# Where ScalarE's side jobs stand in the self-attention loop of a twelve-block decoder kernel

## The chip, the cores and the metric

The kernel runs on one core of one Trainium2 chip. The metric is the device time of one launch in microseconds. The kernel before took 6675.73 us, the median of three runs (6670.41 to 6685.69).

## The reference

Twelve residual blocks run on x, 16 sequences of 100 tokens and 128 features, float32, each on a layer normalisation of x:

```python
for layer in range(4):
    x = x + self_attention(norm(x))    # blocks 0, 1, 2, 3
    x = x + cross_attention(norm(x), ctx)
    x = x + feed_forward(norm(x))
```

The diff touches self-attention alone. All four have 16 heads, with head width 8 for queries and keys. Blocks 0, 1 and 3 are causal, with values of width 8; block 0 scales its values by a gate and blocks 0 and 3 have biases. Block 2 is a differential attention, with two softmaxes, values of width 16 and a root mean square over each head's result:

```python
att1 = softmax(einsum('bhtd,bhsd->bhts', q1, k1) * scale)
att2 = softmax(einsum('bhtd,bhsd->bhts', q2, k2) * scale)
y = einsum('bhts,bhse->bhte', att1 - lam * att2, v)
y = y * rsqrt(mean(y * y, axis=-1, keepdims=True) + RMS_EPS) * subln_w
y = y * (1.0 - LAMBDA_INIT)
return y.transpose(0, 2, 1, 3).reshape(B, T, 2 * C) @ c_w.T
```

## The kernel before

Each engine has its own program, written out by hand, and the engines meet only in counting semaphores: `then_inc` raises one when an instruction is complete, `wait_ge` holds the issuing engine until it is there, and `sem_inc(…, -1)` takes it back. Every engine runs its program in order, so the order of the calls in each program is the schedule. SP loads and reloads the stacked queries and keys; POOL only clears two tiles at the start of a self-attention.

A self-attention first projects queries and keys, then runs a loop of units, `all_units(nsm, unit)`. In blocks 0, 1 and 3 (`nsm=1`, "stages" 0, 1 and 3 below) there are 4 units of 4 sequences each; in block 2 (`nsm=2`, stage 2) there are 8 units of 2 sequences, each with both softmaxes. A unit has 8 steps k, and a step treats 8 of the 16 heads for one sequence (and one softmax). The main work of a step, by engine:

- TensorE: `turn(k)` transposes the probabilities of step k (line 2575), when `probs_ready` says that Exp(k) is complete and `probsT_ready` that the transposes of step k-1 have been copied; then `scores(k+2)` (lines 2562, 2563), `values(k-1)` (line 2591), and at some steps one side job at the end.
- VectorE: `shift(k)` takes each head's maximum off (lines 1673, 1674), at some steps `normalise`, and `update` once in a unit. In stage 2, step 2 also has `finish` for the unit before: it sums squares, signals `rms_sum`, waits for `rms_root`, and normalises (lines 1698 to 1705).
- ScalarE: Exp(k) of the shifted scores (line 1157), and the two copies of turn(k) out of PSUM (line 1169).

The side jobs on TensorE stand at fixed steps: `value_rows` (lines 2546, 2547), the value projection for the next unit, at the steps `VALUES_AT = {1: (0, 1, 2, 6), 2: (0, 1)}`; `features` (line 2604), which transposes the result of the unit before, at `TURNS_AT = {1: (3,), 2: (3, 4)}`; and `project` (line 2613) at step 5. ScalarE copies the result of the first two out of PSUM bank 6 (lines 1128 and 1136): each copy waits for TensorE's job (`proj_full`, `y_turned`), and `own` has ScalarE wait for the copy's own completion before it goes on. The last unit has no value rows and the first no features. In stage 2, ScalarE also runs `root` at step 2 (line 1143): Sqrt for VectorE's `finish`, which needs another function table than Exp does, so that a table load goes ahead of it and another ahead of the next Exp.

TensorE's unit, which the diff does not touch, is this:

```python
for k in range(8):
    turn(k, first and k == 0)
    if k < 6:
        scores(k + 2, par)
    ...
    if k > 0:
        values(k - 1, par)
    ...
    if k in VALUES_AT[nsm] and not last:
        value_rows(u + 1, VALUES_AT[nsm].index(k))
    if not first and k in TURNS_AT[nsm]:
        features(1 - par, k - TURNS_AT[nsm][0])
```

In ScalarE's unit of the kernel before, the copy of the side job of step k-1 (`sides(k - 1, …)`) stands between Exp(k) and the two copies of turn(k), and `root` between Exp(2) and that.

Of the kernel before, what the change touches and what calls it, by code (L numbers as in the profile page):

```python
# [350 lines left out]
def build(nc, dram, where, out):  # L351
# [16 lines left out]
    def W(stage, name):  # L368
        rows, at, cols = where[stage][name]
        return packed[stage][0:rows, at:at + cols]  # L370
# [31 lines left out]
    def shared(shape, dt=F32):  # L402

        n = math.prod(shape[1:])
        words = {F32: n, F32R: n, BF16: -(-n // 2), U8: -(-n // 4)}[dt]
        v = arena[0:shape[0], filled[0]:filled[0] + words]
        filled[0] += words
        assert filled[0] <= ARENA, filled
        if dt != F32:
            v = v.bitcast(dt)[:, 0:n]  # L410
        if len(shape) == 3:
            v = v.rearrange("p (a b) -> p a b", b=shape[2])
        return v
# [4 lines left out]
    gate = shared([S, B])  # L418
# [46 lines left out]
    u = [shared([C + 1, HEADS, S]) for i in range(2)]  # L465
# [93 lines left out]
    def bank(n, cols=GT, rows=128, at=0):  # L559
        return ps[0:rows, n, at:at + cols]  # L560

    def group(t, g):
        return t[:, GB * g:GB * g + GB, :]

    def eps_col(i):
        return eps[:, i:i + 1]

    def bs(v):
        return v.rearrange("p (b t) -> p b t", t=S)
# [30 lines left out]
    VALUES_AT = {1: (0, 1, 2, 6), 2: (0, 1)}  # L600
    TURNS_AT = {1: (3,), 2: (3, 4)}

    def all_units(nsm, unit):

        for u in range(4 * nsm):
            unit(u, u % 2, u == 0, u == 4 * nsm - 1)
# [449 lines left out]
    def _(act):  # L1056
# [11 lines left out]
        def self_attention(n):  # L1068
            cfg = SELF[SA[n]]
            nsm, vw = cfg["nsm"], cfg["vw"]  # L1070

            def own(ins):
                ins.then_inc(s.act_done, 1)
                act.wait_ge(s.act_done, 1)
                act.sem_inc(s.act_done, -1)

            if cfg.get("diff"):
                act.wait_ge(s.bn_var, 1)
                act.sem_inc(s.bn_var, -1)
                nc.scalar.activation(col[:, 2:3], col[:, 2:3], ACT.Sqrt, bias=eps_col(0)).then_inc(s.bn_dev, 1)  # L1080
                act.wait_ge(s.lam_sum, 1)
                act.sem_inc(s.lam_sum, -1)
                nc.scalar.activation(col[0:S, 4:6], col[0:S, 4:6], ACT.Exp).then_inc(s.lam_exp, 1)
            act.wait_ge(s.stage_act, 1)
            act.sem_inc(s.stage_act, -1)

            def heads(to, m, g):
                act.wait_ge(s.proj_full, 1)
                act.sem_inc(s.proj_full, -1)
                of = bs(bank(4 * (m % 2) + g))  # L1090
                if cfg["bias"]:
                    own(nc.scalar.activation(group(to, g), of, ACT.Identity, bias=W(SA[n], "bqk")[:, m:m + 1]))
                else:
                    own(nc.scalar.activation(group(to, g), of, ACT.Copy))

            for m in range(2 * nsm):
                if m > 1 and m % 2 == 0:
                    act.wait_ge(s.staging_free, 1)
                    act.sem_inc(s.staging_free, -1)
                if cfg.get("unit"):  # L1100
                    for g in range(NG):
                        if m > 0:
                            act.wait_ge(s.unit_done, 1)
                            act.sem_inc(s.unit_done, -1)
                        heads(mid, m, g)
                        nc.scalar.activation(group(squares, g), group(mid, g), ACT.Square).then_inc(s.head_sq, 1)
                    for g in range(NG):
                        act.wait_ge(s.head_norm, 1)
                        act.sem_inc(s.head_norm, -1)
                        nc.scalar.activation(group(deviation, g), bs(bank(4 * (m % 2) + g)), ACT.Sqrt).then_inc(s.head_dev, 1)  # L1110
                else:
                    for g in range(NG):
                        heads(staged[m % 2][0].bitcast(F32R), m, g)
                        act.sem_inc(s.heads_hi, 1)
            if cfg.get("gate"):
                act.wait_ge(s.gate_logits, 1)
                act.sem_inc(s.gate_logits, -1)
                nc.scalar.activation(gate[:, :], bank(5, B, S), ACT.Exp, scale=-1.0).then_inc(s.gate_exp, 1)
                act.wait_ge(s.gate_clipped, 1)
                act.sem_inc(s.gate_clipped, -1)  # L1120

            def value_rows(par, i, b):
                act.wait_ge(s.proj_full, 1)
                act.sem_inc(s.proj_full, -1)
                w = 16 * (vw + 1)
                v = vaug[:, par, w * i:w * i + w].rearrange("p (h w) -> p h w", w=vw + 1)[:, :, 0:vw]
                of = bank(6, 16 * vw, S).rearrange("p (h w) -> p h w", w=vw)
                own(nc.scalar.activation(v, of, ACT.Copy, scale=gate[:, b:b + 1] if cfg.get("gate") else 1.0))
                act.sem_inc(s.proj_free, 1)
                act.sem_inc(s.v_ready, 1)  # L1130

            def features(c):
                act.wait_ge(s.y_turned, 1)
                act.sem_inc(s.y_turned, -1)
                at = slice(GT // nsm * c, GT // nsm * (c + 1))
                own(nc.scalar.activation(y_feat[:, at], bank(6, GT // nsm), ACT.Copy))
                act.sem_inc(s.proj_free, 1)
                act.sem_inc(s.y_feat_ready, 1)

            def root():  # L1140
                act.wait_ge(s.rms_sum, 1)
                act.sem_inc(s.rms_sum, -1)
                nc.scalar.activation(y_rms[:, :], y_rms[:, :], ACT.Sqrt, bias=eps_col(0)[0:S], scale=1 / 16).then_inc(s.rms_root, 1)

            def sides(k, u, par, first, last):

                if k in VALUES_AT[nsm] and not last:
                    i = VALUES_AT[nsm].index(k)
                    value_rows(1 - par, i, 4 * (u + 1) + i if cfg.get("gate") else None)
                if not first and k in TURNS_AT[nsm]:  # L1150
                    features(k - TURNS_AT[nsm][0])

            def unit(u, par, first=False, last=False):
                for k in range(8):
                    act.wait_ge(s.shifted, 1)
                    act.sem_inc(s.shifted, -1)
                    nc.scalar.activation(probs[:, k % 2, :].rearrange("p (c t) -> p c t", c=2),
                                         ps[0:S, 2 * (k % 2):2 * (k % 2) + 2, 0:GT], ACT.Exp,
                                         scale=float(cfg["scale"])).then_inc(s.probs_ready, 1)
                    if not first and k == 2 and cfg.get("diff"):  # L1160
                        root()
                    if k > 0:
                        sides(k - 1, u, par, first, last)
                    elif not first:
                        sides(7, u - 1, 1 - par, u == 1, False)
                    for c in range(2):
                        act.wait_ge(s.turned, 1)
                        act.sem_inc(s.turned, -1)
                        nc.scalar.activation(probsT[:, k % 2, c * GT:c * GT + GT], bank(4 + c, GT, S),
                                             ACT.Copy).then_inc(s.probsT_ready, 1)  # L1170

            for i in range(4 // nsm):
                value_rows(0, i, i)
            all_units(nsm, unit)
            if cfg.get("diff"):
                root()
            for c in range(nsm):
                features(c)
# [295 lines left out]
        act.wait_ge(s.start_act, 1)  # L1474
        act.sem_inc(s.start_act, -1)
        stages(layernorm, self_attention, cross_heads, cross_single, cross_narrow, feed_forward, film_block)


# [1764 lines left out]
```

## Time and profile before

| | |
|---|---|
| median of three runs | 6675.73 us (6670.41 to 6685.69) |
| the profiled execution | 6675.73 us, with a span of 6673.9 us |
| TensorE matmul, busy | 5278.0 us, 79% |
| VectorE, busy | 3622.0 us, 54% |
| ScalarE, busy | 2220.6 us, 33% |
| POOL, busy | 1644.6 us, 25% |
| mean granted TensorE clock | 0.745 of full speed |

The profile shows one execution. PE is TensorE's matmuls, PEld its weight loads, DVE is VectorE, ACT is ScalarE. The unit loops of the four self-attentions lie at about 88 to 275 us, 2033 to 2203 us, 2747 to 3078 us and 4499 to 4690 us of the span. Ends of matmuls are modelled, so that a matmul may seem to end after the next has begun. A name such as ACTq L1168 or PEq L2571 as the releaser of a wait says that the engine's own queue had just passed the semaphore instruction of that line.

### The profile page before, as it was taken

The numbers are of one execution on the slowest core, as the hardware profiler recorded it, in microseconds if no ns is written. First come the engines' busy times: TensorE is split into PE (matmuls) and PEld (weight loads), VectorE is DVE, ScalarE is ACT, GpSimd is POOL, SyncE is SP. The second block draws the span as 40 slices with busy tenths as digits, with TensorE's granted clock in tenths as the row PEclk, the third lists the DMA queues.
The fourth block names the chain that finished last, engine by engine and source line by source line (L and its number), as shares of the span: only waits on it lengthen the run. The fifth ranks groups of instructions, "written<-read, shape, count | busy, mean of one in ns | idle before, by whom it ended". The sixth has DMA issues, their size and how long they took to land. (4 is left out here: it accounts for less than half of the span.)

```text
span 6673.9 us, 83173 instructions
## 1 busy us (share of the span) xinstructions
PE 5278.0 (79%) x22198; PEld 3707.0 (56%) x22198; DVE 3622.0 (54%) x5355; ACT 2220.6 (33%) x3354; POOL 1644.6 (25%) x979
## 2 busy tenths in 40 slices
PE   7899999998988766697888888739667666663588
PEld 6788788886447553595555555419343334332344
DVE  3344444443443224455666666463577777776544
ACT  2255555553223111342555555413111111110122
POOL 0055666552000000001666666300000000000000
PEclk6599999997995667555999999855555555555699
DMA  2100000000113121210111111010000000000011
GB/s 69 44 9 21 15 15 15 15 15 11 40 28 64 35 59 51 70 41 26 43 45 39 44 44 42 12 35 16 15 14 19 13 13 13 13 11 0 0 41 41
DMA packets 153360, 193.05 MB, mean 29 GB/s; under 512 B 91760, under 2 KB 136576, under 8 KB 152864
## 3 DMA queue, kind: packets, MB, share of 16 engines
q1 hardware_dynamic: 152992, 188.87, 11.8%
q8 instruction: 142, 2.33, 0.1%
q14 instruction: 226, 1.85, 0.1%
HBM read 134.07 MB, written 19.05 MB: 23 GB/s over the span
## 5 line engine op out<-in xcount | busy, mean ns | idle before, releaser
L1018 POOL TENSOR_TENSOR pexp_lo<-arena,pexp_hi 128x800 fp32r<-128x800 f32 x384 | 727.3, 1894 | 418.2 <-POOLq L1017 417.7
L973 POOL TENSOR_TENSOR pexp_lo<-arena,pexp_hi 128x800 fp32r<-128x800 f32 x384 | 637.7, 1661 | 467.6 <-POOLq L972 467.6
L1888 DVE TENSOR_REDUCE arena<-ps 128x1 f32<-128x482 f32 (+3 forms) x624 | 393.3, 657 | 383.7 <-DVEq L1866 368.9
L2033 DVE TENSOR_REDUCE arena<-ps 100x1 f32<-100x482 f32 (+1 forms) x768 | 477.3, 656 | 217.1 <-DVEq L2002 203.9
L3090 PE MATMUL ps<-arena 100*128 100x100 f32 (+1 forms) x1536 | 338.1, 420 | 321.1 <-PEq L3086 321.1
L3090 PEld LDWEIGHTS ps<-arena 100*128 100x128 f32 (+1 forms) x1536 | 323.1, 318 | 354.8 <-issue 354.8
L1251 ACT ACTIVATE arena<-ps 128x800 f32<-128x800 f32 x384 | 322.1, 839 | 515.5 <-ACTq L1249 511.5
L2591 PEld LDWEIGHTS ps<-arena 100*100 100x100 f32 x2560 | 450.2, 280 | 19.4 <-issue 6.3
L1317 ACT ACTIVATE arena<-ps 128x800 f32<-128x800 f32 x384 | 321.6, 837 | 406.1 <-ACTq L1311 400.9
L2591 PE MATMUL ps<-arena 100*100 100x9 f32 (+1 forms) x2560 | 425.1, 310 | 4.0 <-PEq L2583 2.1
L2945 PE MATMUL ps<-kst,qs 96*100 96x482 f32 (+1 forms) x768 | 336.4, 439 | 115.8 <-PEq L2905 111.6
L2312 DVE MATCH_REPLACE8 arena<-arena 100x1444 f32<-100x1444 f32 x256 | 421.8, 1648 | 1.0 <-issue 0.3
L1045 POOL TENSOR_SCALAR arena<-arena 1x1444 bf16<-1x1444 uint8 x16 | 81.0, 5062 | 1345.4 <-POOLq L1043 1345.4
L1673 DVE TENSOR_REDUCE arena<-ps 100x8 f32<-100x800 f32 x160 | 158.7, 992 | 403.4 <-DVEq L1670 403.4
L3078 PE MATMUL ps<-ctxT,arena 96*100 96x482 f32 (+1 forms) x384 | 362.2, 1046 | 0.0
L3185 PE MATMUL ps<-arena,chunk 128*128 128x400 f32 x648 | 285.9, 523 | 71.6 <-PEq L3184 71.1
L2309 DVE MAX8 arena<-arena 100x8 f32<-100x1444 f32 x192 | 319.9, 1666 | 28.0
L1252 ACT ACTIVATE pexp_hi<-ps 128x800 fp32r<-128x800 f32 x384 | 319.6, 832 | 0.0
L1318 ACT ACTIVATE pexp_hi<-ps 128x800 fp32r<-128x800 f32 x384 | 319.4, 832 | 0.0
L2415 DVE TENSOR_TENSOR arena<-ps,arena 128x400 f32<-128x400 f32 x256 | 147.0, 574 | 293.3 <-DVEq L2406 183.2
L1364 ACT ACTIVATE arena<-ps 100x482 f32<-100x482 f32 (+1 forms) x192 | 95.6, 571 | 604.3 <-ACTq L1362 604.3
L2837 PE MATMUL ps<-pexp_hi,ctxk_hi 128*97 128x400 f32 (+1 forms) x768 | 279.2, 364 | 15.2 <-PEq L2832 13.1
(354 smaller groups left out, 10589.4 us busy)
## 6 DMA issues: line engine op xcount, KB each, us to landing
ctxT<-in_ctxT SPq DMA_DIRECT2D x64, 541.5 KB
ctxk<-in_ctx SPq DMA_DIRECT2D x48, 528.0 KB
kst<-mid SPq DMA_DIRECT2D x128, 180.5 KB, 3.1
heads_dram<-arena SPq DMA_DIRECT2D x20, 800.0 KB
chunk<-in_ff_chunks SPq DMA_DIRECT2D x77, 193.0 KB, 2.4
arena<-gate_dram SPq DMA_DIRECT2D x64, 200.0 KB, 3.1
kst<-xn SPq DMA_DIRECT2D x64, 180.5 KB, 2.9
q_rows<-heads_dram SPq DMA_DIRECT2D x36, 200.0 KB
```

Of the source, the lines that this page charges most:

```text
L973: own(nc.gpsimd.tensor_tensor(pexp_lo[p % 3][:, :, :], pexp[p % 3], pexp_hi[p % 3][:, :, :], ALU.subtract))
L1018: own(nc.gpsimd.tensor_tensor(pexp2_lo[p % 3][:, :, :], pexp2[p % 3], pexp2_hi[p % 3][:, :, :], ALU.subtract))
L1251: nc.scalar.activation(pexp[p % 3], of, ACT.Exp, scale=scale).then_inc(s.pexp_ready, 1)
L1317: nc.scalar.activation(pexp2[p % 3], of, ACT.Exp, scale=scale).then_inc(s.pexp_ready, 1)
L1888: peak = nc.vector.tensor_reduce(mparts[0:at.stop - at.start, m, c:c + 1], bank(k, z - a, at.stop - at.start), AX.X, ALU.max)
L2033: peak = nc.vector.tensor_reduce(mparts2[:, h, c:c + 1], bank(k, z - a, S), AX.X, ALU.max)
L2309: nc.vector.max(top8[:, r, :], left).then_inc(s.dve_done, 1)
L2312: nc.vector.match_replace(left, top8[:, r, :], sc if r == 0 else left, TAKEN).then_inc(s.dve_done, 1)
L2591: last = mm(bank(7, vw + 1, S, h * (vw + 1)), probsT[:, k % 2, c * GT + j * S:c * GT + j * S + S], vaug[:, par, at:at + vw + 1], start=Tru ...
L2945: ins = mm(bank(k, z - a, S), qs[par][0:C, g, S * (h % 4):S * (h % 4) + S], kst[0:C, g, a:z], start=True, stop=True)
L3078: ins = mm(to, qv[:, h, :], ctxT[par][0:C, a:z], start=False, stop=True)
L3090: ins = mm(bank(6, S, r, t % 4 * S), kept[:, h, 128 * t:128 * t + r], turn_scale[:, h, :], start=h == 0, stop=h == TH - 1)
```

## The change

ScalarE's unit is put in another order. `sides` is dissolved. In step k ScalarE now runs Exp(k), then the two copies of turn(k), then the copy of the value rows of the same step k, then `root` at step 2, then the copy of the features of the same step k. Before, the side copies of step k came in step k+1, behind Exp(k+1) and ahead of the copies of turn(k+1), and `root` came directly behind Exp(2). TensorE, VectorE, SP and POOL keep their programs.

```diff
-            def sides(k, u, par, first, last):
-
-                if k in VALUES_AT[nsm] and not last:
-                    i = VALUES_AT[nsm].index(k)
-                    value_rows(1 - par, i, 4 * (u + 1) + i if cfg.get("gate") else None)
-                if not first and k in TURNS_AT[nsm]:
-                    features(k - TURNS_AT[nsm][0])
-
             def unit(u, par, first=False, last=False):
                 for k in range(8):
                     act.wait_ge(s.shifted, 1)
...
                                          scale=float(cfg["scale"])).then_inc(s.probs_ready, 1)
-                    if not first and k == 2 and cfg.get("diff"):
-                        root()
-                    if k > 0:
-                        sides(k - 1, u, par, first, last)
-                    elif not first:
-                        sides(7, u - 1, 1 - par, u == 1, False)
                     for c in range(2):
                         act.wait_ge(s.turned, 1)
                         act.sem_inc(s.turned, -1)
                         nc.scalar.activation(probsT[:, k % 2, c * GT:c * GT + GT], bank(4 + c, GT, S),
                                              ACT.Copy).then_inc(s.probsT_ready, 1)
+                    if k in VALUES_AT[nsm] and not last:
+                        i = VALUES_AT[nsm].index(k)
+                        value_rows(1 - par, i, 4 * (u + 1) + i if cfg.get("gate") else None)
+                    if not first and k == 2 and cfg.get("diff"):
+                        root()
+                    if not first and k in TURNS_AT[nsm]:
+                        features(k - TURNS_AT[nsm][0])
```

## Rows read from the trace of the kernel before

**Rows 1.** The page's top: busy time, and the clock in 40 slices.
```profile
PE 5278.0 (79%) x22198; PEld 3707.0 (56%) x22198; DVE 3622.0 (54%) x5355; ACT 2220.6 (33%) x3354; POOL 1644.6 (25%) x979
...
PEclk6599999997995667555999999855555555555699
```

**Rows 2.** The four unit loops as windows (stretch, length, busy by engine, PEclk, DMA).
```profile
88.00:275.00 187.00, 184.87 (x954) 170.38 (x954) 74.31 (x100) 61.19 (x111) 0.00 (x0) 0.51 0.20 47
2033.00:2203.00 170.00, 165.89 (x930) 155.16 (x931) 71.05 (x96) 59.67 (x111) 0.00 (x0) 0.55 0.17 31
2747.00:3078.00 331.00, 314.75 (x1744) 301.50 (x1744) 177.75 (x245) 141.09 (x241) 0.00 (x0) 0.52 0.13 30
4499.00:4690.00 191.00, 188.28 (x958) 173.81 (x958) 73.25 (x100) 60.64 (x112) 0.00 (x0) 0.50 0.08 15
```

**Rows 3.** TensorE's waits in stage 2 (total us, times, longest).
```profile
PE ps L2575 <- PEq L2571: 13.6, 8, 3.4
```

**Rows 4.** Timeline, stage 3: turns and side copies (start, us, engine, operation, idle before).
```profile
4600.76 1.54 PE L2575 MATMUL ps<-w_const,arena 100*100 100x100 f32 x8
4601.10 0.28 ACT L1128 ACTIVATE arena<-ps 100x128 f32<-100x128 f32 x1 [3.97 <-ACTq L1124]
...
4619.77 1.54 PE L2575 MATMUL ps<-w_const,arena 100*100 100x100 f32 x8
4620.10 0.50 ACT L1136 ACTIVATE arena<-ps 128x400 f32<-128x400 f32 x1 [3.38 <-ACTq L1134]
```

**Rows 5.** Timeline of ScalarE, stage 0: value copy and turn copies behind it.
```profile
141.41 0.37 ACT L1128 ACTIVATE arena<-ps,arena 100x128 f32<-100x128 f32 x1 [3.97 <-ACTq L1124]
142.13 1.11 ACT L1169 ACTIVATE arena<-ps 100x400 f32<-100x400 f32 x2 [0.35 <-ACTq L1168]
```

**Rows 6.** Timeline, stage 2, steps 1 to 4 of a middle unit.
```profile
2827.76 1.54 PE L2575 MATMUL ps<-w_const,arena 100*100 100x100 f32 x8
2830.68 1.28 ACT L1143 ACT_TABLE_LOAD   x1
2831.97 0.32 ACT L1143 ACTIVATE arena<-arena,eps 100x32 f32<-100x32 f32 x1
2832.44 0.35 DVE L1703 RECIPROCAL arena<-arena 100x32 f32<-100x32 f32 x1 [2.09 <-DVEq L1702]
2833.28 1.54 PE L2575 MATMUL ps<-w_const,arena 100*100 100x100 f32 x8
2833.61 0.38 ACT L1128 ACTIVATE arena<-ps 100x256 f32<-100x256 f32 x1 [1.32 <-ACTq L1124]
2834.82 0.99 DVE L1673 TENSOR_REDUCE arena<-ps 100x8 f32<-100x800 f32 x1 [0.35 <-DVEq L1670]
2838.51 0.84 ACT L1157 ACTIVATE arena<-ps 100x800 f32<-100x800 f32 x1
2839.65 1.54 PE L2575 MATMUL ps<-w_const,arena 100*100 100x100 f32 x8 [1.63 <-PEq L2571]
...
2844.93 0.34 ACT L1136 ACTIVATE arena<-ps 128x200 f32<-128x200 f32 x1 [2.38 <-ACTq L1134]
```

**Rows 7.** Timeline, stage 2, last unit: turns 2 and 3, second copy.
```profile
3043.21 1.55 PE L2575 MATMUL ps<-w_const,arena 100*100 100x100 f32 x8
3044.89 0.50 ACT L1169 ACTIVATE arena<-ps 100x400 f32<-100x400 f32 x1 [0.16 <-ACTq L1168]
3051.39 1.54 PE L2575 MATMUL ps<-w_const,arena 100*100 100x100 f32 x8 [3.43 <-PEq L2571]
```

**Rows 8.** The openings of stages 1 and 2 as windows.
```profile
2037.00:2048.00 11.00, 10.21 (x96) 9.47 (x96) 8.39 (x10) 5.82 (x12) 0.00 (x0) 0.97 0.01 2
2750.00:2759.00 9.00, 7.68 (x68) 6.63 (x67) 6.66 (x9) 5.95 (x12) 0.00 (x0) 0.88 0.12 29
```

**Rows 9.** Timeline of TensorE, stage 1's opening: turns 2 and 3.
```profile
2040.59 0.87 PE L2575 MATMUL ps<-w_const,arena 100*100 100x100 f32 x8
2043.64 0.85 PE L2575 MATMUL ps<-w_const,arena 100*100 100x100 f32 x8
```

## The prediction

> **What bounds the kernel now.** I read the page's top first: TensorE is busy 79% of the span, ScalarE, the engine whose program is edited, 33%, and the granted clock swings between the lower level (1.2 GHz, shown as 5) and nearly the upper one (2.4 GHz) [rows 1]. The page's chain of the work that ended last has only the last step of the program in it, so it says nothing of this edit. The edit lies in the four self-attention loops, so I cut the span by stage. In their unit loops TensorE is busy 98.9% of 187 us, 97.6% of 170 us, 95.1% of 331 us and 98.6% of 191 us, VectorE some 40 to 54%, ScalarE 32 to 43%, at a mean clock of 0.50 to 0.55 [rows 2]. So TensorE has no slack there and the two others have much. The only wait in the steady steps of TensorE's chain of waits is eight times, 13.6 us, in front of a turn, all in stage 2 [rows 3]. Whatever new idleness the edit gives TensorE goes straight into the time; whatever it gives ScalarE alone is free.
>
> Next I read one step of the timeline, TensorE beside ScalarE. TensorE's order in step k is: turn(k) (needs Exp(k)), scores(k+2), values(k-1), then the side job, then turn(k+1) (needs Exp(k+1)). ScalarE's order before is: Exp(k+1), then the side job's copy, then the copies of turn(k+1). So Exp(k+1) is long done when TensorE finishes the side job, and turn(k+1) starts at once. In stage 3, turn starts at 4600.76 and the value copy, which waits for the side job, at 4601.10 [rows 4].
>
> **What the edit does.** No instruction is added or removed, and no DMA or queue of SP or POOL is passed. The side job's copy moves from behind Exp(k+1) to ahead of it, since it now ends step k. The side job is the last thing TensorE does in step k. So ScalarE's wait for it (on the projection or turn being complete) now has Exp(k+1) queued behind it, and TensorE's turn(k+1) waits for Exp(k+1). It becomes a loop between two engines: TensorE side job, ScalarE copy, ScalarE Exp, TensorE turn. TensorE has nothing else it may issue.
>
> *Value copy, stages 0, 1 and 3.* Copy starts at 4601.10 as before (it waited for TensorE alone), takes 0.28; then 0.35 for the copy's own completion wait, as the idle in front of the turn copies shows [rows 5]; Exp 0.83 (0.84 in the row); and 0.30 from Exp's end (2838.51 + 0.84 = 2839.35) to turn's start at 2839.65 [rows 6]. Turn would start at 4602.86 rather than 4600.76: 2.10 us. In stage 0 the copy takes 0.37 [rows 5], with the same offset: 0.34 + 0.37 + 0.35 + 0.83 + 0.30 = 2.19. Stage 1 has the copy of stage 3; I take 2.10. There are four per unit in three of the four units, 12 a stage: 12 x (2.19 + 2.10 + 2.10) = 76.7 us.
>
> *Feature copy, stages 0, 1 and 3.* 4620.10 - 4619.77 = 0.33, + 0.50 + 0.35 + 0.83 + 0.30 = 2.31 us [rows 4]; one per unit in three units, 9 in all: 20.8 us.
>
> *Stage 2, eight units.* Value copy at k=0 (and k=1 of unit 0): 0.33 + 0.38 + 0.35 + 0.83 + 0.30 = 2.19 [rows 6], 7 + 1 times: 17.5 us. Feature copies at k=3 and 4: with the offset 0.33 of the other feature copies, 0.33 + 0.34 + 0.35 + 0.83 + 0.30 = 2.15 [rows 6], 14 times: 30.1 us. Then the root. Before, it ran directly behind Exp(2), from 2830.68 to 2832.29, before turn(2) had even started at 2833.28. VectorE waits for it, normalises (2832.44) and only then starts the shift of step 3 (2834.82), which Exp(3) needs; from root's end to turn(3) are 2839.65 - 2832.29 = 7.36 us [rows 6]. That path already costs TensorE the eight waits [rows 3]. Now the root stands behind the copies of turn(2), and turn(2) itself is late by the value copy of k=1. From turn(1) at 2827.76: value copy at 5.85 (2833.61), + 0.38 + 0.35 + 0.83 + 0.30 = turn(2) at 7.71; its two copies end 2.18 later at 9.9 (as in the last unit, 3045.39 - 3043.21 [rows 7]); root with its table load 1.61, to 11.5; + 7.36 = turn(3) at 18.9. Before it was 2839.65 - 2827.76 = 11.9. So k=1 and the root together cost 7.0 us in each of six units: 42.0 us. In the last unit there is no value copy: turn(2) 3043.21, copies end 3045.39, root ends 3047.0, turn(3) 3054.4 against 3051.39 [rows 7]: 3.0 us. Stage 2: 17.5 + 30.1 + 42.0 + 3.0 = 92.6 us.
>
> Here a rule of the skill can be weighed. The rows show no idle time in front of the root's table load, which runs straight behind Exp(2) and lasts 1.28 us [rows 6]. The Trainium skill, page "ScalarE: Activation LUTs", section "What ACT_TABLE_LOAD costs", gives 1283 ns for the load and adds a drain of about 1380 ns to each switch. The load agrees with this trace; the drain is not seen in it, so the sum goes without. If the switch, now behind two copies, did pay it, the sum by the page would be an estimated 7 x 1.38 = 9.7 us higher. The numbers of switches stay the same.
>
> *What is covered.* Side copies no longer stand in front of the turn copies, and the root no longer in front of turn copies in the last unit. I cost that at nothing: turn(k+2) needs them more than 2 us later. Cover gone, it would be worth at most the 13.6 us of rows 3. VectorE's shift of step k+2 follows scores(k+2), issued ahead of the new idle time, so it is done in time.
>
> *The clock.* The loop's terms are ScalarE times and do not depend on TensorE's clock. But the loops' mean clock is above 0.50 by 0.01, 0.05, 0.02 and 0 [rows 2]; as time at the upper level that is 0.02 x 187 + 0.10 x 170 + 0.04 x 331 = 34 us, each of which saves as much of lower-level work. Two such stretches open stages 1 and 2 (0.97 over 11 us, 0.88 over 9 us [rows 8]). If new idleness loses all, it costs 34 us; at the other end nothing. In an opening stretch the same length now holds about one step fewer, worth 5.5 - 3.05 = some 2.5 us each [rows 6, 9], and of the scattered rest I let a third go: I take 10 us.
>
> Sum: 76.7 + 20.8 + 92.6 = 190.1, + 10 = 200 us. The profiled execution spans 6673.9 us and took 6675.73, which is also the median of the three; 6675.7 + 200 = 6876 us.
>
> **Rivals.**
> 1. *Hidden in ScalarE's slack, no change: 6676 us.* For it: ScalarE is busy a third and idles 3 to 4 us a step. Against: that idle time is waiting for the very TensorE work that the copy now waits for; it cannot be moved ahead of it. It decides if turn(k+1) still starts within 0.1 us of the side job.
> 2. *Faster: 6662 us.* The turn copies, freed from the side copies ahead of them (0.28 to 0.50 plus 0.35 each [rows 4, 5]), let the next turn go earlier. Its whole price is the 13.6 us TensorE waits before turns [rows 3]. It decides only if those waits end on turn copies. The row shows turn(3) 0.30 behind Exp(3), with the copies of turn(2) long over, so this speaks against it.
> 3. *Clock lost wholly: 6675.7 + 190 + 34 = 6900 us.* More idle time takes the upper level away everywhere. The Trainium skill, page "TensorE: Matmul & The Clock Gate", section "Part 1: The HAM clock gate", has it that a busy TensorE is released to 2.4 GHz and an idle one falls back. The rows disagree with the first half: TensorE is busy 98.6% of 191 us at 0.50 [rows 2]. By the second half the change can lose only the 34 us.
> 4. *Part of it overlaps: about 6780 us.* The pair of side waits in consecutive steps could share slack, for instance if TensorE was itself limited by VectorE in such steps. Half of 190 is 95, + 10. The steady steps show no wait in stages 0, 1 and 3, which speaks against it.
> 5. *Clock rises: under 6675.* Steps at the upper level take 3.05 us [rows 9] rather than 5.5 [rows 6]; if it held through the loops it would outweigh every stall. Nothing shows idleness bringing it: the waits of rows 3 stand in a stage at 0.52.
>
> **How the numbers follow.** Forecast 0.82, with its own range 6850 to 6895; rival 3 0.08, rival 4 0.05, rival 1 0.02, rival 2 0.01, rival 5 0.02. The total range is 6840 to 6915: low is 190 less 0.15 on each of 73 handoffs (11), less 15 for clock and the other stages' scatter; high is 190 + 34 + 15. The runs before spread by 0.2% (6670 to 6686), about what this kernel's measurement can tell from no change. Faster by over 0.2% 0.03, within 0.02, slower 0.95.
>
> **What would show it.** TensorE idle before turns: some 200 us in total, about 2.1 to 2.3 us in each of 73 places and 6 to 7 us in front of seven turns of stage 2; VectorE waiting for the root some 10 us rather than 2.1; the table load of the root behind turn copies; the same instruction counts; the stages beyond the loops unchanged; the mean clock of the loops nearer 0.50. It is wrong if turns still follow side jobs at once, or if the loops' clock moves by more than 0.05.

## The result, and the profile after

The changed kernel takes 6880.8 us (median of four runs, 6873.81 to 6896.88) against 6673.07 us before (median of four as well, 6665.18 to 6685.69): a ratio of 1.0321, with a 95% interval of 1.0299 to 1.0343. That is 3.2% slower. Forecast were 6876 us, and 6840 to 6915 as the range.

The page's top after the change, with the costliest group that is new among the large ones (busy, mean ns, idle before and what ended it):

```profile
PE 5319.9 (77%) x22198; PEld 3730.9 (54%) x22198; DVE 3622.7 (53%) x5355; ACT 2229.9 (32%) x3354; POOL 1643.6 (24%) x979
...
PEclk5589999997985577555899999865555555555689
...
L2568 PE MATMUL ps<-w_const,arena 100*100 100x100 f32 x1280 | 246.1, 373 | 201.5 <-PEq L2564 189.1
```

The instruction counts are those of [rows 1], so no work was added. The turns (line 2568, formerly 2575) now have 201.5 us of idle TensorE ahead of them. TensorE's chain of waits has the number and the longest, to be held against [rows 3]:

```profile
PE ps L2568 <- PEq L2564: 189.1, 80, 6.4
```

Eight waits of 13.6 us have become 80 waits of 189.1 us: 73 behind side jobs and 7 in front of the turn that needs the root's result. (Some 12 us are the first turns of the four loops, the same before and after.)

Next the four loops, each cut from its first turn to its last. Before:

```profile
89.90:269.00 179.10, 179.09 (x921) 164.86 (x922) 72.69 (x98) 59.47 (x109) 0.00 (x0) 0.51 0.21 48
2033.80:2195.90 162.10, 160.16 (x898) 149.71 (x898) 69.70 (x94) 58.13 (x109) 0.00 (x0) 0.55 0.18 32
2747.40:3072.40 325.00, 309.15 (x1711) 296.07 (x1712) 177.35 (x245) 139.98 (x239) 0.00 (x0) 0.52 0.13 31
4500.30:4682.30 182.00, 182.00 (x922) 167.75 (x922) 71.59 (x96) 58.67 (x109) 0.00 (x0) 0.50 0.08 15
```

And after (the columns are those of [rows 2]: length, then busy TensorE, weight loads, VectorE, ScalarE, POOL, then the clock):

```profile
89.00:304.30 215.30, 185.14 (x921) 166.50 (x922) 72.71 (x98) 61.35 (x109) 0.00 (x0) 0.50 0.18 41
2075.40:2280.30 204.90, 175.70 (x898) 160.85 (x898) 69.69 (x93) 60.41 (x109) 0.00 (x0) 0.50 0.14 25
2830.90:3252.30 421.40, 317.98 (x1711) 295.78 (x1712) 177.32 (x245) 143.25 (x239) 0.00 (x0) 0.51 0.10 24
4690.70:4902.80 212.10, 183.07 (x922) 164.60 (x922) 71.60 (x96) 60.39 (x109) 0.00 (x0) 0.51 0.07 12
```

The loops grow by 36.2, 42.8, 96.4 and 30.1 us, 205.5 us together, of the 216.2 us that the two spans differ by (6890.1 - 6673.9). The remaining 10.7 us lie outside the loops, where nothing was changed; the five stretches outside the loops differ by -4.3 to +10.5 us, and the runs of one kernel scatter by some 20 us. VectorE's busy time in the loops is the same to 0.1 us. TensorE's rises by 31.5 us (830.4 to 861.9) and its idle time by 174.0.

One step, in stage 3, beside [rows 4]:

```profile
4812.34 1.54 PE L2568 MATMUL ps<-w_const,arena 100*100 100x100 f32 x8 [1.89 <-PEq L2564]
4818.34 0.75 PE L2540 MATMUL ps<-w_sa,xn 128*100 128x128 f32 x2
4819.21 0.28 ACT L1128 ACTIVATE arena<-ps 100x128 f32<-100x128 f32 x1 [4.70 <-ACTq L1124]
4819.84 0.84 ACT L1149 ACTIVATE arena<-ps 100x800 f32<-100x800 f32 x1 [0.35 <-ACTq L1148]
4820.97 1.54 PE L2568 MATMUL ps<-w_const,arena 100*100 100x100 f32 x8 [1.89 <-PEq L2564]
```

Read it as a ring: TensorE's side job (line 2540), ScalarE's copy 0.12 us behind its end, Exp 0.35 us behind the copy, turn 0.29 us behind Exp. From turn to turn are 8.63 us. Before, the same step took 6.54 us, from 4600.76 [rows 4] to this turn:

```profile
4607.30 1.54 PE L2575 MATMUL ps<-w_const,arena 100*100 100x100 f32 x8
```

And the root in stage 2, beside [rows 6]:

```profile
2934.50 1.54 PE L2568 MATMUL ps<-w_const,arena 100*100 100x100 f32 x8 [2.00 <-PEq L2564]
2942.23 1.54 PE L2568 MATMUL ps<-w_const,arena 100*100 100x100 f32 x8 [2.00 <-PEq L2564]
2944.42 1.28 ACT L1143 ACT_TABLE_LOAD   x1
2945.72 0.32 ACT L1143 ACTIVATE arena<-arena,eps 100x32 f32<-100x32 f32 x1
2946.18 0.35 DVE L1696 RECIPROCAL arena<-arena 100x32 f32<-100x32 f32 x1 [11.30 <-DVEq L1695]
2952.26 0.84 ACT L1149 ACTIVATE arena<-ps 100x800 f32<-100x800 f32 x1
2953.39 1.54 PE L2568 MATMUL ps<-w_const,arena 100*100 100x100 f32 x8 [6.42 <-PEq L2564]
```

VectorE waits 11.3 us for the root where it waited 2.09, and TensorE 6.42 us for the turn behind it where it waited 1.63. From turn(1) to turn(3) are 18.89 us; the forecast had 18.9 from rows of before alone.

### The profile page after: what moved, and what is told of

Its sections match the earlier page's. It is cut to its first block and busy times, and to the rows that moved or that the text cites. A ratio compares the mean times of both kernels' runs of the same rounds, so it can differ in the third digit from the quotient of the medians.

```text
span 6890.1 us, 83173 instructions
## 1 busy us (share of the span) xinstructions
PE 5319.9 (77%) x22198; PEld 3730.9 (54%) x22198; DVE 3622.7 (53%) x5355; ACT 2229.9 (32%) x3354; POOL 1643.6 (24%) x979
## 5 line engine op out<-in xcount | busy, mean ns | idle before, releaser
L2568 PE MATMUL ps<-w_const,arena 100*100 100x100 f32 x1280 | 246.1, 373 | 201.5 <-PEq L2564 189.1
L2568 PEld LDWEIGHTS ps<-w_const,arena 100*100 100x100 f32 x1280 | 209.1, 207 | 240.1 <-issue 239.2
```

The lines of the kernel that those rows point to most:

```text
L2568: last = nc.tensor.transpose(bank(4 + c, S, S, j * S), probs[:, k % 2, at:at + S], ident[0:S, 0:S])
```

## The experiments

Theory A: a side copy ahead of the next Exp makes a ring between TensorE and ScalarE, whose ScalarE time is added to the step; the root behind the turn copies makes the path through VectorE longer. Rival B: the loss comes mostly through TensorE's clock. Rival C: what counts is the place among the turn copies, or ScalarE's own load.

All twelve kernels are given by the ratio of their time to that of the kernel before, timed beside them, with its 95% interval. A time behind it in us is the ratio's difference from 1, times 6673 us. Each also has its four loops measured in its own trace, from first turn to last. That sum is 848.2 us before and 1053.7 after. It comes from one execution each, but leaves out the scatter of the rest of the kernel, and so resolves differences that the ratio doesn't.

**Parts of the change, one at a time**

*Value copies early.* ScalarE's unit keeps `root` and the features in `sides`:

```diff
...
                                              ACT.Copy).then_inc(s.probsT_ready, 1)
+                    if k in VALUES_AT[nsm] and not last:
+                        i = VALUES_AT[nsm].index(k)
+                        value_rows(1 - par, i, 4 * (u + 1) + i if cfg.get("gate") else None)
```

> The value copies alone stand in the step of their side job, ahead of the next Exp; features and root stay as before. Own theory (each early side copy makes a loop TensorE side job, ScalarE copy, Exp, turn): 36 copies of 2.10 to 2.19 us (76.7 us), 8 in stage 2 of 2.19 (17.5), and in six units of stage 2 the value copy at step 1 delays Exp(2) and so the root behind it, 4.5 us each (27): 121 us, and up to 20 us of lost upper clock: 6795 to 6815 us. Rival (the loss is the clock's or the root's): under 40 us.

Measured: 1.0184 (1.0139 to 1.0229), 123 us more; loops 981.1 us, +132.9. TensorE's waits before turns are now these:

```profile
PE ps L2575 <- PEq L2571: 124.7, 57, 4.0
```

57 waits are 50 new ones, one for each value copy, and the seven at the root. The 121.2 us of the ring and the delayed root leave 11.7 us of the loops' growth. By stages they are 9.3 us in stage 1, whose clock is 0.51 (0.55 before), 4.3 in stage 2 at 0.50 (0.52 before) and -1.9 in stage 0 at 0.53 (0.51 before), so they go with the clock.

*Features early.* The same with `features`, and the values left in `sides`.

> The feature copies alone stand early. Own theory: 9 x 2.31 + 14 x 2.15 = 51 us, with 0 to 10 us of lost clock: 6724 to 6734 us. Rival (only the root and the value copies matter): no change.

Measured: 1.0061 (1.0036 to 1.0086), 41 us more; loops 899.1 us, +50.9, where A gave 50.9, and the loops' clocks are those of before.

```profile
PE ps L2575 <- PEq L2571: 59.9, 31, 3.4
```

31 waits are the old eight and 23 new ones, one for each feature copy.

*Root late.*

```diff
-                    if not first and k == 2 and cfg.get("diff"):
-                        root()
                     if k > 0:
                         sides(k - 1, u, par, first, last)
...
                                              ACT.Copy).then_inc(s.probsT_ready, 1)
+                    if not first and k == 2 and cfg.get("diff"):
+                        root()
```

> The root alone is moved behind the two turn copies of step 2; side copies as before. Own theory: root's end moves from 4.53 to 9.3 us behind turn(1) in six units (4.8 us each) and 3.0 us in the last: 32 us, 6705 us. Rival (turn copies freed from the root help, since the next turn waits for them): up to 14 us faster, 6660 us.

Measured: 1.0034 (1.0008 to 1.0061), 23 us more; loops 880.2 us, +32.0. The number of waits is the old one, only their length grew:

```profile
PE ps L2575 <- PEq L2571: 45.2, 8, 6.4
```

13.6 to 45.2 is 31.6 us. The three parts give 132.9 + 50.9 + 32.0 = 215.8 us against 205.5 for the whole. A expects an overlap too: by its working the parts are 121.2 + 50.9 + 31.8 = 203.9 us and the whole 190.1. Moved alone, the value copy of step 1 and the root each put the root behind TensorE's value product of step 1, and together they pay for that wait once.

*Side copies behind the turn copies, but still a step late.*

```diff
-                    if k > 0:
-                        sides(k - 1, u, par, first, last)
...
                     for c in range(2):
                         act.wait_ge(s.turned, 1)
...
+                    if k > 0:
+                        sides(k - 1, u, par, first, last)
```

> Side copies stay one step late, so behind the next Exp, but stand behind that step's turn copies; root directly behind Exp(2) as before. Own theory: what costs is standing ahead of the next Exp, not the place among the copies: no change, 6673 us, within 0.3%. Rival (the copies' order matters): up to 14 us faster if turn copies were late, or tens of us slower if bank 6 comes free too late.

Measured: 0.9985 (0.9960 to 1.0009); loops 844.4 us, -3.8 (stage 1, at a clock of 0.58 for 0.55, is 4.8 us shorter, stage 2 3.9 longer). The interval allows 0.4% at most, against the 3.2% of the change. That takes the place among the turn copies out (C): what costs is standing ahead of the next Exp.

**One cost doubled**

Each value copy is made twice, in the changed kernel and in the kernel before:

```diff
                 own(nc.scalar.activation(v, of, ACT.Copy, scale=gate[:, b:b + 1] if cfg.get("gate") else 1.0))
+                own(nc.scalar.activation(v, of, ACT.Copy, scale=gate[:, b:b + 1] if cfg.get("gate") else 1.0))
```

> The changed kernel with each value copy made twice, one after the other with its own completion wait. Own theory (the copy is in the loop between the engines): 50 copies at 0.28 to 0.38 + 0.35 us = 36 x 0.66 + 14 x 0.73, less 0 to 4 us: 33 us above the changed kernel, and some 240 us above the kernel before. Rival (lost clock or VectorE sets the time): nothing above the changed kernel.

> The kernel before with each value copy made twice. Own theory: the second copy stands ahead of the turn copies but behind the next Exp, so it is hidden: within 0.2% of the kernel before, or up to 5 us from the upper-clock openings. Rival (ScalarE's own load or the turn copies count): about 33 us slower.

Measured: in the changed kernel 1.0334 (1.0296 to 1.0373), loops 1076.2 us, 22.5 more than without; in the kernel before 0.9990 (0.9969 to 1.0011), loops 853.3 us, 5.1 more. The first ratio can't be told from the changed kernel's own, 1.0321 (1.0299 to 1.0343); the reading rests on the traces. In the changed kernel the 80 waits before turns grew from 189.1 to 212.8 us while TensorE's busy time in the loops stayed (861.9 and 862.3). In the kernel before, the eight waits grew by 2.7 us only, and 3.1 of the 5.1 us are in stage 1, whose clock is 0.53 for 0.55. So the same copy is on the path in the one order and nearly hidden in the other, which is A and not C. But 22.5 is not 33. ScalarE's timeline of the changed kernel with two copies, stage 3, says why:

```profile
4810.62 0.28 ACT L1128 ACTIVATE arena<-ps 100x128 f32<-100x128 f32 x1 [2.42 <-ACTq L1124]
4811.02 0.28 ACT L1129 ACTIVATE arena<-ps 100x128 f32<-100x128 f32 x1
4811.65 0.84 ACT L1150 ACTIVATE arena<-ps 100x800 f32<-100x800 f32 x1 [0.35 <-ACTq L1149]
```

The second copy starts 0.40 us behind the first: its completion wait costs 0.12, not 0.35. The 0.35 ahead of Exp has several more semaphore instructions in it (freeing the bank, announcing the values, taking `shifted`). With 0.12, the second copies are worth 12 x 0.49 + 24 x 0.40 + 14 x 0.50 = 22.5 us, the sum that was measured.

**The clock**

Products whose result the scores overwrite are added ahead of them, in the score banks, `n` in each of the two banks of a step (the runs have the number in place of `n`).

```diff
                     g, at = 2 * half + c, slice(S * i, S * i + S)
+                    for extra in range(n):
+                        mm(bank(2 * (k % 2) + c, GT, S), ident_bf[0:S, 0:S], causal_bf[:, :], start=True, stop=True)
```

In the kernel before, first with n = 2 (four a step), then with n = 1:

> The kernel before with four bf16 products 400 columns wide added to each step, into the score banks ahead of the scores that overwrite them. They add 4 x 0.33 = 1.3 us a step at the lower clock, 160 steps: 213 us slower, 6885 us, if the granted clock stays at 0.50. If the clock goes to the upper level with denser work, a step takes 3.05 + 0.7 us and not 5.2 to 5.7: 160 x 1.6 = 250 us faster, 6420 us.

> As the run before with two such products a step: 107 us slower if the clock stays at 0.50; if it goes to the upper level, a step takes about 3.4 us: 160 x 1.9 = 300 us faster, 6370 us; a clock between the levels on the mean gives a time between.

Measured: n = 2 1.0035 (1.0009 to 1.0060), n = 1 1.0107 (1.0066 to 1.0148). With n = 1 the loops take 893.7 us, 45.5 more, at clocks of 0.54, 0.65, 0.56 and 0.50 in stages 0 to 3: a clock between the levels and a time between the two forecasts. With n = 2 neither expectation came: the loops of stages 1 and 3 got shorter (130.1 and 170.2 us for 162.1 and 182.0) and those of stages 0 and 2 longer (195.7 and 357.4 us), at these clocks in stages 0 to 3 (the last column but two):

```profile
90.00:290.00 200.00, 199.12 (x1063) 173.34 (x1064) 73.23 (x98) 60.19 (x111) 0.00 (x0) 0.58 0.17 43
2042.00:2176.00 134.00, 130.32 (x1039) 115.18 (x1039) 70.07 (x94) 56.92 (x111) 0.00 (x0) 0.89 0.22 38
2723.00:3084.00 361.00, 351.22 (x1979) 316.94 (x1979) 177.64 (x245) 140.11 (x241) 0.00 (x0) 0.59 0.12 28
4512.00:4686.00 174.00, 172.70 (x1062) 150.92 (x1063) 72.04 (x97) 58.02 (x111) 0.00 (x0) 0.68 0.08 15
```

Then n = 4, in the kernel before and in the changed kernel:

> The kernel before with eight wide bf16 products a step. The run with four had the clock at 0.58, 0.89, 0.59 and 0.68 in the four loops and came out near the kernel before. If eight hold the upper level, a step takes 3.05 + 8 x 0.17 = 4.4 us: some 100 to 150 us faster than the kernel before, 6550 us. If the clock stays at 0.50, 8 x 0.33 x 160 = 420 us slower.

> The changed kernel with the same eight products a step. Own theory: the loop of side job, copy, Exp and turn is made of ScalarE times, so at whatever clock the two share it costs the same 190 us over the run above, if anything somewhat more as the root path then is longer than the step. Rival (the change costs mostly by the lower clock): at a common upper clock the difference falls under 100 us.

Measured: 0.9901 (0.9865 to 0.9936), 6602.6 us, in the kernel before; 1.0491 (1.0453 to 1.0530), 7004.6 us, in the changed one. In the kernel before the gain is 66 us and not 100 to 150: only stages 0 and 1 came to the upper level. The loops with n = 4 in the order of before:

```profile
92.30:233.50 141.20, 140.81 (x1162) 123.45 (x1162) 72.72 (x98) 56.80 (x108) 0.00 (x0) 0.98 0.26 61
1994.10:2126.10 132.00, 131.60 (x1137) 117.26 (x1138) 69.72 (x93) 55.48 (x108) 0.00 (x0) 1.00 0.21 38
2677.80:3017.30 339.50, 301.29 (x2207) 263.15 (x2208) 177.30 (x245) 134.78 (x238) 0.00 (x0) 0.82 0.12 29
4441.10:4598.30 157.20, 156.83 (x1162) 134.00 (x1162) 71.61 (x96) 55.93 (x109) 0.00 (x0) 0.87 0.09 17
```

and in the changed order:

```profile
91.90:314.90 223.00, 192.46 (x1161) 158.02 (x1162) 72.72 (x98) 59.84 (x108) 0.00 (x0) 0.72 0.16 39
2071.50:2295.90 224.40, 194.93 (x1137) 161.40 (x1138) 69.78 (x94) 58.88 (x108) 0.00 (x0) 0.68 0.12 23
2874.60:3361.80 487.20, 401.66 (x2208) 338.06 (x2208) 177.66 (x245) 141.07 (x239) 0.00 (x0) 0.62 0.08 20
4796.70:5022.10 225.40, 196.33 (x1162) 161.42 (x1162) 71.62 (x96) 58.83 (x109) 0.00 (x0) 0.71 0.06 12
```

The difference of the two is 402 us in the medians and 390.1 in the loops, neither 190 nor under 100. The ring itself is what A says; at the upper level, too, the turn waits 1.98 us behind the side job:

```profile
161.46 0.46 PE L2540 MATMUL ps<-w_sa,xn 128*100 128x128 f32 x2
163.91 1.54 PE L2570 MATMUL ps<-w_const,arena 100*100 100x100 f32 x8 [1.98 <-PEq L2566]
```

But the side job before the wait is at the upper level (0.46 us, against 0.75 at the lower one) and the turn after it at the lower (1.54, against 0.85). TensorE's busy time in the loops is 985.4 us for 730.5: the busy time is 254.9 us longer for the same products, nearly all of it lost clock, and 135.2 us are idle time (its waits before turns went from 38.7 to 174.0 us). My expectation held the clock to be common to both; it wasn't. In this pair B is larger than A; in the change itself it is not.

**Toward a faster kernel**

VectorE's `finish` is cut in two: the sum of squares and the request for the root stay in step 2, and what needs the root comes behind the shift of step 3.

```diff
                     if not first and k == 2:
-                        finish(1 - par)
+                        finish(1 - par, 0)
+                    if not first and k == 3:
+                        finish(1 - par, 1)
```

> The kernel before, where VectorE in stage 2 asks for the root in step 2 as before but takes it up only after the shift of step 3, so that Exp(3) doesn't wait for the root. Own theory: seven of the eight waits in front of turns go, 13.2 us: 6662 us, 0.2% faster. Rival (the table load ahead of Exp(3) is what turn(3) waits for): no change.

Measured: 0.9984 (0.9963 to 1.0006), which by itself doesn't tell a gain from none. The trace does: loops 831.3 us, 16.9 less, of them 12.9 in stage 2, and the only wait left of the old eight is

```profile
PE ps L2581 <- PEq L2577: 0.4, 1, 0.4
```

> The two edits that came out fastest together, on the kernel before: eight wide bf16 products a step, and VectorE taking the root up behind the shift of step 3. In the run with the products alone, stage 2 stood at a mean clock of 0.82, with 38.7 us of waits in front of turns, 5.8 us at the root. Theory (the waits themselves are what takes the clock down there): both go, the clock of stage 2 comes above 0.95 and its loop from 340 to about 290 us: 6555 us. Rival (the clock in stage 2 falls because it has fewer wide products): only the waits go, 6570 to 6590 us.

Measured: 0.9860 (0.9833 to 0.9886), 6587.9 us, the lowest of all: 1.4% faster than the kernel before. Its interval overlaps that of n = 4 alone (0.9865 to 0.9936), so its lead over that rests on the loops, 753.9 us for 769.9. Stage 2's loop is 318.6 us instead of 339.5:

```profile
2688.60:3007.20 318.60, 303.75 (x2207) 265.05 (x2208) 177.36 (x245) 135.14 (x238) 0.00 (x0) 0.83 0.13 30
```

Only waits went (the turns' from 38.7 to 14.3 us); the clock is 0.83 after 0.82. The time is the rival's: the root's long wait is not what keeps stage 2 from the upper level. The rival's reason, fewer wide products, was not tested, and what does keep it down was not settled; waits of 14.3 us are still there.

## Why the prediction was right, and where it was off

That 6876 us comes within 5 us of the median says less than the terms do, since the runs of one kernel scatter by some 20 us.

- *TensorE bounds the loops, so its new idle time is the loss.* Shown. VectorE's busy time did not move, ScalarE's by 9 us in four loops, and 174.0 of the 205.5 us are idle TensorE. The other 31.5 are taken apart below. The exact count, 73 side jobs and 7 roots, is in the chain of waits.
- *Value copies, 2.10 us each.* 8.63 - 6.54 = 2.09 in stage 3. The name of one piece of it was wrong: 0.35 us is not the copy's completion wait, which costs 0.12, but that and the semaphore instructions up to Exp.
- *Feature copies.* 50.9 us forecast for stages 0 to 3 together, 50.9 measured alone.
- *Root.* 18.9 us from turn(1) to turn(3) forecast, 18.89 measured; moved alone, 31.8 us by the same working, 32.0 measured. Only the wait of VectorE was given too roughly, some 10 us for 11.3.
- *Idle time per place* was forecast as 2.1 to 2.3 us; the profile has 1.89 to 2.00. The delay of the turn is 2.1; 0.2 of it had been overlap of modelled ends with the turn, which now counts as busy time (73 x 0.2 = 15 of TensorE's 31.5 us more).
- *Table load.* It still follows the instruction ahead of it at once (2944.42 behind a copy that ends at 2944.40), and lasts 1.28 us. The drain of about 1.38 us that the Trainium skill has for each switch, page "ScalarE: Activation LUTs", section "What ACT_TABLE_LOAD costs", is not in this trace either: by that rule turn(3) would have come at an estimated 20.3 us (18.89 + 1.38) and not at 18.89.
- *The clock: the term that was mis-sized.* I took 10 us. The loops grew by 205.5 - 190.1 = 15.4 us beyond the ring and the root. The step that failed is that the opening stretches of stages 1 and 2 would keep the upper level and merely hold one step fewer. They lost it wholly; the windows that answer to [rows 8] are:

```profile
2078.00:2089.00 11.00, 7.05 (x36) 6.13 (x35) 3.98 (x4) 3.23 (x6) 0.00 (x0) 0.50 0.00 1
2833.00:2842.00 9.00, 6.69 (x31) 5.08 (x29) 3.98 (x4) 2.48 (x6) 0.00 (x0) 0.50 0.13 33
```

The experiments show which part of the change did it. The first 14 us of the loops of stages 1 and 2, in the kernel before, with the root late, and with the values early:

```profile
2033.80:2047.80 14.00, 13.16 (x107) 11.98 (x108) 8.33 (x11) 7.55 (x15) 0.00 (x0) 0.86 0.06 11
2747.40:2761.40 14.00, 12.66 (x93) 11.24 (x94) 9.74 (x12) 7.37 (x14) 0.00 (x0) 0.74 0.19 47
2029.00:2043.00 14.00, 13.19 (x109) 12.01 (x110) 8.44 (x10) 7.55 (x15) 0.00 (x0) 0.87 0.06 12
2742.10:2756.10 14.00, 12.69 (x92) 11.25 (x93) 9.69 (x12) 7.38 (x14) 0.00 (x0) 0.74 0.19 47
2047.30:2061.30 14.00, 10.03 (x49) 8.89 (x50) 3.98 (x4) 4.24 (x8) 0.00 (x0) 0.50 0.05 10
2819.80:2833.80 14.00, 9.98 (x48) 8.33 (x49) 5.09 (x6) 4.63 (x9) 0.00 (x0) 0.50 0.18 47
```

They stand at 0.50 in all three kernels without added products that have the value copies early (the changed one, the values alone, and the changed one with doubled copies), and at 0.79 to 0.87 and at 0.74 in the six that have them late: the value copies of the first steps are the only parts of the change that put waits into an opening. A mean of 0.86 and 0.74 is the upper level for 72% and 48% of the 14 us, 10 and 7 us. With it lost, the same work takes 17 us more, which is also what is left of TensorE's 31.5 us beyond the 15 us above.

Stage 1 grew by 10.7 us beyond its ring (42.8 against 32.1) and stage 2 by 3.8 (96.4 against 92.6); stage 0 made 3.0 more, and stage 3 2.0 less, with some upper-level time gained (0.50 to 0.51). Stage 1's clock moved by 0.05, just up to the bound that the prediction gave as a sign of being wrong. So the truth lay between the forecast and rival 3.

The Trainium skill, page "TensorE: Matmul & The Clock Gate", section "Part 1: The HAM clock gate", says that idleness takes the upper level away: here it did in both openings, and with the dense products from 0.98 to 0.72 in stage 0. That a busy TensorE is released stays at odds with [rows 2], at 98.6% busy as the profile counts it and 0.50.

- *The rivals.* Slack of ScalarE (1), freed turn copies (2) and half the stalls hidden (4) are excluded, by the doubled copy, by the side copies behind the turn copies, and by the loops' sum. The clock did not rise (5): over the span it went from 0.745 to 0.733.

## What to carry to other kernels

In programs that run in order on two engines, ask of each consumer's position which instruction of the producer it waits for and what the producer needs next: a copy that waits for the last product of a step must stand behind whatever the first product of the next step needs, however idle its engine is. Price the ring from the rows of before (handoff, copy, semaphore instructions, the instruction it was put ahead of, handoff); it came out here to 0.1 us a step. And price the clock separately, by the stretches at the upper level: it is a small term where they are few (some 15 of 205.5 us in the change), and was the largest where they were the rule (some 255 of 390.1 us with n = 4). Look in particular at whether a new wait falls into such a stretch: here both stretches that got one lost the upper level for their whole length.

## What the runs showed of the hardware that was not expected

A TensorE that was busy 95 to 100% of the time stood at 0.50 to 0.55 of its clock in these loops, and at 0.98 and 1.00 in two of them after eight further bf16 products of 400 columns were added to each step, so that stage 0's loop fell from 179.1 to 141.2 us with more work in it. A ScalarE copy that waits for its own completion costs only 0.12 us beyond its duration when another follows.
